# Block attention: chores in smaller pieces at 144 places per phase instead of 48, dependent VectorE operations apart

## The chip, the cores and the metric

The kernel runs on one core of one Trainium2 chip. A core has five engines, each with its own queue of instructions: TensorE (matmuls, transposes, and weight loads that overlap them), VectorE, ScalarE, GpSimd and SyncE (transfers). They meet through semaphores. The metric is the device time of one execution in microseconds (us); lower is better.

## The reference

Three residual blocks on x of shape 4 x 512 x 256, with a mixture-of-experts block used twice. The change touches the third alone, block attention (`_L0_attn_b_ref`), run with 32 heads of 8 values and blocks of 32 keys:

```python
q, k = (_rope(q), _rope(k))
kmean = k.reshape(B, NC, C, H, D).mean(axis=2)
gate = jnp.einsum('bshd,bnhd->bhsn', q, kmean)
gate = jnp.where(future[None, None], NEG, gate)
gate = jnp.where(self_blk[None, None], -NEG, gate)
_, topk_idx = jax.lax.top_k(gate, TOPK)          # 4 blocks for each query and head
scores = jnp.einsum('bshd,bthd->bhst', q, k) * scale
scores = jnp.where(allowed, scores, NEG)         # chosen block and not in the future
p = jax.nn.softmax(scores, axis=-1)
o = jnp.einsum('bhst,bthd->bshd', p, v)
g = (hidden_states @ Wg1.T @ Wg2.T).reshape(B, S, H, D)
rms = jax.lax.rsqrt(jnp.mean(o * o, axis=-1, keepdims=True) + EPS)
o = o * rms * o_norm_weight * jax.nn.sigmoid(g)
return o.reshape(B, S, H * D) @ Wo.T
```

## The kernel before, in words

The program runs latent attention with experts, then block attention, then the experts again. Block attention works on halves: one batch element (512 tokens, four tiles of 128) and 16 of its 32 heads. Eight halves give eight score phases, written out by `chain`: two in the opening, four in a loop that is run twice with two each, two in the closing, with short phases around them that only make or only finish.

A score phase has 48 steps (`STEPS`): 8 pairs of heads by 6 pieces (`FILL1`). In a step TensorE does a **first pass** (scores of one piece into one of two banks, L1490 and L1492), VectorE takes the row **maximum** from the bank (L1813). A first pass waits until the maximum of two steps ago is done. Ten steps later (`LAG`) come the **second pass** (scores again, transposed, with the maximum as extra rows, L1521 and L1525), the **exponential** on ScalarE (L1687), and the **values** (L1542). When a pair's six maxima are there, VectorE splits them in two parts (`split_maximum`, L1824 and L1825), TensorE turns them (`turn_maximum`, L1502) and ScalarE copies them into the queries (`keep_maximum`, L1671).

Beside the steps each phase has **chores**, which make the next half ready and finish the last one. For each tile i of the next half, with places counted from `START[i]`: TensorE projects (`project`, L1438); VectorE rotates (L1741 to L1743); GpSimd adds (L1909); VectorE splits into bf16 parts (`split`, L1753 and L1754); GpSimd builds the rows (L1919 to L1928); TensorE makes block means and gates (L1449, L1450, L1454); VectorE masks them, finds the greatest with MAX8 (`greatest`, L1772 to L1781), marks the chosen ones and writes the selection row (`choose`, L1790 to L1802); TensorE turns the rows in four parts f = 0 to 3 through one bank, T1 (`turn_rows`, L1475); ScalarE copies each part out (`keep_keys`, L1651, `keep_queries`, L1656). The last half's finish: turn and normalize values (`turn` L1551, `normal` L1835 and L1836), squares on GpSimd (L1942), mean square on VectorE (L1867, L1868), four powers on GpSimd (`PROOT`, L1947), the product with them and with the gate on VectorE (L1872, L1875), the output projection (`add_project`, L1573) and its addition to x (L1863). One phase in two also makes the layer norm of a batch element (L1881 to L1891).

The order is written out by a table: `START = [0, 10, 20, 31]` and a list of steps for each chore (`ROWS = [8, 10, 13, 14]` and so on). Each engine's program is a loop over the 48 steps in which a chore is written where its step comes up; an engine runs its queue strictly in that order, and a wait holds up all that stands behind it.

`Links` (L50) makes a dependent pair of VectorE operations safe: the first raises a semaphore and VectorE waits for it at once, ahead of the second:

```python
self.n += 1
ins.then_inc(self.sem, 1)
self.eng.wait_ge(self.sem, self.turned + self.n)
```

## Time and profile before

| | us |
|---|---|
| median of 3 runs | 1179.92 (1166.38 to 1182.57) |
| the profiled execution | 1179.78, span 1178.0 |
| TensorE busy | 894.2 (76%) |
| VectorE busy | 762.0 (65%) |
| ScalarE busy | 638.4 (54%) |
| GpSimd busy | 489.4 (42%) |

The profile is of one execution. PE is TensorE's matmuls and PEld its weight loads, DVE is VectorE, ACT is ScalarE, POOL is GpSimd. L1813 is line 1813 of the kernel. A row of a timeline has start, duration, engine, line, operation, output and inputs, and the count; in brackets is the idle time ahead of it and who ended that. The granted clock (PEclk) is a share of TensorE's full 2.4 GHz; 0.50 is 1.2 GHz. The eight score phases lie between 412 and 968 us.

### The profile page before, as it was taken

How to read it: one execution, taken by the hardware profiler on the slowest of the kernel's cores; microseconds unless marked ns; L12 is line 12 of the kernel's file. 1: busy time of each engine (PE TensorE's matmuls, PEld its weight loads, DVE VectorE, ACT ScalarE, POOL GpSimd, SP SyncE). 2: the span in 40 equal slices, each digit the busy share in tenths (PEclk: the TensorE clock that was granted, in tenths of full speed). 3: DMA queues.
4: the chain of work that ended last, by engine and by line, in shares of the span. 5: the costliest groups of instructions: out<-in, count | busy, mean ns of one | idle time of the engine just before them, and what ended most of it. 6: DMA issues, size and time to landing. Idle time of an engine off the chain costs nothing. (4 is left out here: it accounts for less than half of the span.)

```text
span 1178.0 us, 22424 instructions
## 1 busy us (share of the span) xinstructions
PE 894.2 (76%) x6745; PEld 600.3 (51%) x6808; DVE 762.0 (65%) x3662; ACT 638.4 (54%) x1204; POOL 489.4 (42%) x608
## 2 busy tenths in 40 slices
PE   3578895699616588888889878888888893698970
PEld 2356564388503345555455545455455551657860
DVE  2989967243452478687886867877778861463342
ACT  2354552168503456777676756677777771125860
POOL 1444434351553333263461634635347044146244
PEclk9688988799856689999999998999999996588995
DMA  8900000529530000000000000000000000517854
GB/s 255 285 1 1 2 1 19 192 79 321 178 91 1 1 1 1 1 2 1 2 1 2 2 3 1 2 1 2 3 1 2 1 2 1 161 58 262 287 171 134
DMA packets 70655, 74.62 MB, mean 63 GB/s; under 512 B 6905, under 2 KB 66434, under 8 KB 70530
## 3 DMA queue, kind: packets, MB, share of 16 engines
q1 hardware_dynamic: 64386, 56.33, 14.9%
q0 software_dynamic: 6144, 16.79, 4.5%
q8 instruction: 59, 0.97, 0.3%
q14 instruction: 66, 0.54, 0.2%
HBM read 38.23 MB, written 34.87 MB: 62 GB/s over the span
## 5 line engine op out<-in xcount | busy, mean ns | idle before, releaser
L1813 DVE TENSOR_REDUCE b_negmax<-b_bank 128x1 f32<-128x384 f32 (+3 forms) x384 | 225.6, 594 | 117.8 <-PE b_bank L1492 111.9
L1687 ACT ACTIVATE b_PT<-b_bank 128x512 f32<-128x512 f32 x320 | 189.4, 598 | 107.2 <-PE b_bank L1525 105.3
L1490 PE MATMUL b_bank<-b_KT,b_QT 128*128 128x128 bf16 (+3 forms) x453 | 113.4, 299 | 28.0 <-DVE b_negmax L1813 24.7
L1909 POOL TENSOR_TENSOR b_rot<-b_rotA,b_rotB 128x256 f32<-128x256 f32 x32 | 23.2, 726 | 254.5 <-DVE b_rotB L1743 248.6
L1521 PE MATMUL b_bank<-b_QT,b_KT 128*128 128x128 bf16 (+2 forms) x508 | 122.6, 304 | 1.1 <-ACT b_PT L1687 0.5
L1475 PE MATMUL b_bank<-b_identb,b_rows 128*128 128x128 bf16 x1024 | 83.8, 228 | 50.5 <-ACT b_QT L1656 21.7
L507 DVE COPY f_w_now<-f_w 128x512 f32 x124 | 54.4, 439 | 86.8 <-PE f_bank L355 43.3
L1475 PEld LDWEIGHTS b_bank<-b_identb,b_rows 128*128 128x128 bf16 x1024 | 65.4, 102 | 84.1 <-issue 28.7
L1490 PEld LDWEIGHTS b_bank<-b_KT,b_QT 128*128 128x128 bf16 x512 | 45.6, 101 | 106.1 <-DVE b_negmax L1813 65.6
L1947 POOL TENSOR_TENSOR b_rms<-b_ms,minus_half 128x16 f32<-128x16 f32 x32 | 92.7, 2904 | 15.4 <-DVE b_ms L1868 15.4
L1492 PE MATMUL b_bank<-b_identb,b_tri 128*128 128x128 bf16 (+1 forms) x384 | 92.7, 241 | 5.0 <-DVE b_negmax L1813 1.3
L547 POOL DMA_INDIRECT sorted_x<-f_h,f_index x64 | 64.3, 1005 | 70.7 <-DVE f_index L484 52.1
L1542 PE MATMUL b_bank<-b_PT,b_VA 128*32 128x512 f32 (+3 forms) x1024 | 88.4, 441 | 0.0
L1651 ACT ACTIVATE b_KT<-b_bank 128x1024 bf16<-128x1024 bf16 x64 | 65.5, 1023 | 37.3 <-PE b_bank L1475 37.3
L1525 PE MATMUL b_bank<-b_tri,b_identb 128*128 128x256 bf16 (+1 forms) x320 | 81.4, 254 | 0.2
L1438 PE MATMUL b_bank<-b_WT,hT 128*128 128x512 f32 x128 | 78.1, 698 | 4.4 <-PEq L89 2.9
L1656 ACT ACTIVATE b_QT<-b_bank 128x1024 bf16<-128x1024 bf16 x64 | 65.7, 1026 | 27.8 <-PE b_bank L1475 27.5
L1671 ACT ACTIVATE b_QT<-b_bank 4x1024 bf16<-4x1024 f32 x64 | 65.0, 1016 | 4.7 <-PE b_bank L1502 3.2
L558 POOL DMA_INDIRECT f_h<-sorted_y,f_index x32 | 31.5, 985 | 66.2 <-DMA sorted_y<-f_xs 57.0
L1797 DVE MATCH_REPLACE8 b_mk<-b_find,b_gm 128x16 f32<-128x16 f32 x384 | 56.3, 158 | 0.0
L1521 PEld LDWEIGHTS b_bank<-b_QT,b_KT 128*128 128x128 bf16 x512 | 42.5, 99 | 23.6 <-issue 2.8
L997 POOL TENSOR_TENSOR f_xs<-f_xs,a_top 128x1024 f32<-128x1024 f32 x16 | 30.9, 1933 | 48.2 <-DVE a_topd L910 48.2
(271 smaller groups left out, 2125.7 us busy)
## 6 DMA issues: line engine op xcount, KB each, us to landing
f_xs<-sorted_x SPq DMA_DIRECT2D x28, 512.0 KB, 8.0
sorted_y<-f_xs SPq DMA_DIRECT2D x28, 512.0 KB, 7.2
sorted_x<-zeros SPq DMA_DIRECT2D x14, 512.0 KB, 6.1
f_w<-in_L_ffn_Wrt_up_dram SPq DMA_DIRECT2D x32, 128.0 KB, 2.9
f_w<-in_L_ffn_Wrt_down_dram SPq DMA_DIRECT2D x32, 128.0 KB, 3.0
x<-ttn_a_hidden_states_dram SPq DMA_DIRECT2D x4, 512.0 KB, 5.4
out_dram<-x SPq DMA_DIRECT2D x4, 512.0 KB, 4.6
f_xs<-sorted_x SPq DMA_DIRECT2D x4, 384.0 KB, 9.7
```

Source lines behind the costliest of these rows:

```text
L1438: mm = pe.matmul(T0, hT[:, c, i * P:(i + 1) * P], WT[:, c, other, :, :].rearrange("p n o -> p (n o)"), start=(c == 0), stop=(c == DC - 1))
L1475: mm = pe.transpose(turned[:, k * P:(k + 1) * P], rows[:, 8 * f + k, :], identb[:, :])
L1490: pe.matmul(o[:, k, :], QT[:, 2 * p + a, i * P:wd], KT[:, 2 * p + a, 0:wd], start=(k == 0), stop=True, skip_group_check=True)
L1492: pe.matmul(o[:, :, P * i:wd], tri[:, :], identb[:, None, :].broadcast_to([P, len(heads), P]), start=False, stop=True, skip_group_check=Tr ...
L1521: pe.matmul(o, K[:, 2 * q + a, j * P:(j + 1) * P], Q[:, 2 * q + a, j * P:T], start=(len(at) == 1), stop=True, skip_group_check=True)
L1525: pe.matmul(o, identb[:, :], tri[:, None, :].broadcast_to([P, len(at), P]), start=False, stop=True, skip_group_check=True).then_inc(s_s2, 1)
L1542: mm = pe.matmul(V0[32 * s:32 * s + 32, j * P:T], VA[:, j, hd * NV:hd * NV + 32], PT[:, r0[s // 2] + s % 2, AT[j]:AT[j] + T - P * j], star ...
L1651: act.activation(KTn[:, 8 * f:8 * f + 8, i * P:(i + 1) * P], turned.rearrange("p (k t) -> p k t", k=8), ACT.Copy).then_inc(s_tk, 1)
L1656: act.activation(QTn[:, 8 * f:8 * f + 8, i * P:(i + 1) * P], turned.rearrange("p (k t) -> p k t", k=8), ACT.Copy).then_inc(s_tqs, 1)
L1687: act.activation(PT[:, r0:r0 + len(heads), c0:c0 + wd], bank[:, sbank[(N2 * p + n) % 2], 0:wd * len(heads)].rearrange("p (h w) -> p h w", ...
L1813: dve.tensor_reduce(negmax[:, p % 2, i, heads[0]:heads[0] + len(heads)], bank[:, rbank[n % 2], 0:wd * len(heads)].rearrange("p (h w) -> p ...
L1947: pool.tensor_tensor(rms[:, k * HH:(k + 1) * HH], ms[:, k * HH:(k + 1) * HH], minus_half[:, 0:1].broadcast_to([P, HH]), ALU.pow).then_inc( ...
```

## The change

The loops of all four engines run over k in 0 to 143, three places to a step (`GRAIN`), instead of over 48 steps u. The first pass and the maximum stand at a step's first place, the second pass and the exponential at its second (s == 1), and every chore has a place of its own in a new table. Some chores are cut: the projection of a tile into four matmuls of 256 columns instead of two of 512, the match operations into four groups of 4 instead of 5, 6 and 5, the gate mask apart from the MAX8, output projection, addition to x and layer norm by tile, the product with powers and gate in halves. `Links` gets `mark` and `after`: most dependent VectorE pairs have the second half at a later place, with other work between. The semaphore s_og counts two per phase instead of one. The arithmetic is the same.

```diff
+    def mark(self, ins):
         self.n += 1
         ins.then_inc(self.sem, 1)
-        self.eng.wait_ge(self.sem, self.turned + self.n)
+        return self.turned + self.n
+
+    def after(self, mark):
+        self.eng.wait_ge(self.sem, mark)
...
-            START = [0, 10, 20, 31]
+            GRAIN = 3
+            START = [0, 30, 63, 96]
...
-            ROWS = [8, 10, 13, 14]
+            ROWS = [25, 32, 39, 43]
...
-                    mm = pe.matmul(T0, hT[:, c, i * P:(i + 1) * P],
-                                   WT[:, c, other, :, :].rearrange("p n o -> p (n o)"),
-                                   start=(c == 0), stop=(c == DC - 1))
+                    mm = pe.matmul(T0[:, g * 2 * P:(g + 1) * 2 * P], hT[:, c, i * P:(i + 1) * P],
+                                   WT[:, c, other, 2 * g:2 * g + 2, :].rearrange("p n o -> p (n o)"),
+                                   start=(c == 0), stop=(c == DC - 1), skip_group_check=True)
...
-                for u in range(STEPS):
+                for k in range(GRAIN * STEPS):
+                    u, s = k // GRAIN, k % GRAIN
                     p, n = u // N1, u % N1
-                    if w.score:
+                    if s == 0 and w.score:
                         first_pass(p, n)
-                    if n == TMAX and (w.score if p else w.finish):
+                    if k % (GRAIN * N1) == TMAX and (w.score if p else w.finish):
                         turn_maximum(p - 1)
                     q, m = behind(u)
-                    if m < N2 and (w.finish if q < 0 else w.score):
+                    if s == 1 and m < N2 and (w.finish if q < 0 else w.score):
                         second_pass(q, m)
...
-                    link(dve.tensor_copy(hi, rot[:, :, :]))
+                    if part == 0:
+                        dve.wait_ge(s_rot, t + 1)
+                        if above(t):
+                            dve.wait_ge(s_cp, t)
+                        held["hi"] = link.mark(dve.tensor_copy(hi, rot[:, :, :]))
+                        return
+                    link.after(held["hi"])
                     dve.tensor_tensor(rest[:, :, :], rot[:, :, :], hi, ALU.subtract).then_inc(s_lo, 1)
...
-                    if w.finish and u == OG[0]:
-                        dve.wait_ge(s_rms, (w.qf + 1) * NT)
-                        o = Od.rearrange("p i h e -> p (i h) e")
-                        link(dve.tensor_tensor(o, o, rms[:, :, None].broadcast_to([P, NT * HH, HDB]), ALU.mult))
+                    if w.finish and k in OG[0:2]:
+                        j = OG.index(k)
+                        dve.wait_ge(s_rms, w.qf * NT + 2 * j + 2)
+                        o = Od[:, 2 * j:2 * j + 2].rearrange("p i h e -> p (i h) e")
+                        r = slice(2 * j * HH, (2 * j + 2) * HH)
+                        held["og", j] = link.mark(dve.tensor_tensor(o, o, rms[:, r, None].broadcast_to([P, 2 * HH, HDB]), ALU.mult))
```

The places that the text below speaks of, in steps before and in places after: rows of tile i turned at 8, 10, 13, 14 and now 25, 32, 39, 43; keys kept at 9, 11 and 27, 33; queries kept at 14, 15 and 39, 44; place_values at 14 and 34; keep_maximum at 2 of each 6 steps and 7 of each 18 places; rotation 2 and 5; split 4 and 9, 12; means 4 and 13; gates 6 and 21; MAX8 7, 8 and 21 (mask), 24, 25; matches 9, 10, 11 and 26 to 35; squares 17 and 42; mean square 18 and 55, 56; powers 19, 22, 28, 33 and 58, 59, 80, 91; products with powers and gate 37, 39 and 97, 104, 112, 114; normal 28 and 85, 87.

ScalarE, loop body, around the keeping of tile 0's queries (L1656 before, L1665 after; L1638 and L1640 keep values, L1671 and L1680 are keep_maximum, L1646 place_values, L1687 and L1696 the exponential). Before:

```order
L1668 REGISTER_ALU
L1671 ACTIVATE b_QT<-b_bank 4x1024
L1655 REGISTER_ALU
L1656 ACTIVATE b_QT<-b_bank 128x8x128
L1643 REGISTER_ALU
L1646 ACTIVATE b_VA<-b_vhold 128x16x8
L1677 REGISTER_ALU
L1687 ACTIVATE b_PT<-b_bank 128x2x256
L1655 REGISTER_ALU
L1656 ACTIVATE b_QT<-b_bank 128x8x128
```

and after:

```order
L1664 REGISTER_ALU
L1665 ACTIVATE b_QT<-b_bank 128x8x128
L1686 REGISTER_ALU
L1696 ACTIVATE b_PT<-b_bank 128x512
L1677 REGISTER_ALU
L1680 ACTIVATE b_QT<-b_bank 4x1024
L1686 REGISTER_ALU
L1696 ACTIVATE b_PT<-b_bank 128x2x256
L1664 REGISTER_ALU
L1665 ACTIVATE b_QT<-b_bank 128x8x128
```

The first copy of the queries has moved ahead of keep_maximum, and one more exponential stands between the two copies.

GpSimd, loop body, from the squares (L1942 before, L1988 after) through tile 2's rotation (L1909, L1955); the powers are L1947 and L1993. Before:

```order
L1942 TENSOR_TENSOR b_sq<-b_O 128x512
L1947 TENSOR_TENSOR b_rms<-b_ms,minus_half 128x16
L1903 REGISTER_ALU
L1908 ISA
L1909 TENSOR_TENSOR b_rot<-b_rotA,b_rotB 128x256
L1910 CAST b_rows<-b_onehot 128x16x16
L1947 TENSOR_TENSOR b_rms<-b_ms,minus_half 128x16
L1919 TENSOR_TENSOR b_tock<-b_unit 128x1
```

and after, to the next powers:

```order
L1993 TENSOR_TENSOR b_rms<-b_ms,minus_half 128x16 x2
L1949 REGISTER_ALU
L1954 ISA
L1955 TENSOR_TENSOR b_rot<-b_rotA,b_rotB 128x256
L1956 CAST b_rows<-b_onehot 128x16x16
L1965 TENSOR_TENSOR b_tock<-b_unit 128x1
L1966 CAST b_third<-b_rest 128x32x8
L1968 TENSOR_TENSOR b_third<-b_rest,b_third 128x32x8
L1970 TENSOR_TENSOR b_tock<-b_unit 128x1
L1971 COPY b_rows<-b_third 128x16x3x24
L1974 COPY b_rows<-b_third 128x16x24 x3
L1993 TENSOR_TENSOR b_rms<-b_ms,minus_half 128x16 x2
```

The second power has moved from between the rotation and the rows to a place ahead of the rotation.

VectorE, loop body, at a tile's split into a bf16 part and the rest (L1753 and L1754 before, L1764 and L1767 after; L63 and L66 are the wait of `Links`, L1813 and L1831 the maximum, L1846 the second half of `split_maximum`). Before:

```order
L1810 REGISTER_ALU
L1813 TENSOR_REDUCE b_negmax<-b_bank 128x2
L1753 CAST b_third<-b_rot 128x32x8
L63 REGISTER_ALU
L1754 TENSOR_TENSOR b_rest<-b_rot,b_third 128x256
L1810 REGISTER_ALU
```

and after:

```order
L1764 CAST b_third<-b_rot 128x32x8
L66 REGISTER_ALU
L1846 TENSOR_TENSOR b_mrow<-b_negmax,b_mrow 128x4x2
L1828 REGISTER_ALU
L1831 TENSOR_REDUCE b_negmax<-b_bank 128x2
L66 REGISTER_ALU
L1767 TENSOR_TENSOR b_rest<-b_rot,b_third 128x256
```

Two other operations now stand between the cast and the subtraction that needs it.

## Rows read from the trace of the kernel before

**Rows 1.** The page's part 1: busy us, share of the span, instructions.

```profile
PE 894.2 (76%) x6745; PEld 600.3 (51%) x6808; DVE 762.0 (65%) x3662; ACT 638.4 (54%) x1204; POOL 489.4 (42%) x608
```

**Rows 2.** Stretches: from:to, length, busy us of each engine, granted clock, DMA.

```profile
412.00:923.00 511.00, 438.18 (x3847) 259.81 (x3902) 396.13 (x1901) 353.50 (x541) 227.57 (x341) 0.97 0.01 2
923.00:968.00 45.00, 42.80 (x398) 24.48 (x404) 35.11 (x80) 34.12 (x54) 14.00 (x9) 1.00 0.01 2
781.00:851.00 70.00, 61.01 (x556) 36.23 (x564) 55.24 (x267) 50.47 (x78) 33.84 (x49) 1.00 0.01 2
851.00:923.00 72.00, 62.83 (x561) 37.79 (x568) 55.90 (x268) 50.98 (x78) 33.83 (x49) 0.98 0.01 1
```

**Rows 3.** Waits of TensorE, 412 to 923 us: total, times, longest.

```profile
PE b_bank L1490 <- DVE b_negmax L1813: 24.4, 35, 1.5
PE b_bank L1475 <- ACT b_QT L1656: 19.5, 22, 1.6
PE b_bank L1475 <- POOL b_rows L1925: 12.1, 14, 1.1
PE b_bank L1475 <- DVE b_rows L1802: 3.9, 7, 0.6
```

**Rows 4.** Timeline: one first and second pass, and tile 0's queries.

```profile
786.40 0.38 PE L1490 MATMUL b_bank<-b_KT,b_QT 128*128 128x512 bf16 x1
...
786.99 0.38 PE L1573 MATMUL b_bank<-b_WoT,b_OgT 128*128 128x256 f32 x1
...
801.31 1.02 ACT L1656 ACTIVATE b_QT<-b_bank 128x1024 bf16<-128x1024 bf16 x1
...
802.39 0.62 PE L1475 MATMUL b_bank<-b_identb,b_rows 128*128 128x128 bf16 x8 [1.58 <-ACT b_QT L1656]
```

**Rows 5.** Waits of all engines, 412 to 923 us.

```profile
ACT b_PT L1687 <- PE b_bank L1525: 94.6, 117, 4.5
```

**Rows 6.** Stretches around tile 0's wait in the phase from 851; columns of rows 2.

```profile
870.90:873.20 2.30, 0.72 (x9) 0.64 (x10) 0.74 (x3) 2.28 (x4) 0.05 (x1) 0.99 0.03 7
873.30:876.50 3.20, 2.98 (x15) 2.31 (x15) 1.82 (x6) 1.66 (x3) 2.51 (x6) 0.50 0.00 0
```

**Rows 7.** Timeline: GpSimd around squares and powers, TensorE at tile 2's rows.

```profile
807.09 1.04 POOL L1942 TENSOR_TENSOR b_sq<-b_O 128x512 f32<-128x512 f32 x1
...
816.66 2.91 POOL L1947 TENSOR_TENSOR b_rms<-b_ms,minus_half 128x16 f32<-128x16 f32 x1
819.53 0.20 POOL L1919 TENSOR_TENSOR b_tock<-b_unit 128x1 f32<-128x1 f32 x1
...
822.30 0.39 PE L1475 MATMUL b_bank<-b_identb,b_rows 128*128 128x128 bf16 x4 [0.94 <-POOL b_rows L1925]
```

**Rows 8.** Timeline of VectorE: tile 3's split, and its chores to the selection row.

```profile
833.76 0.29 DVE L1753 CAST b_third<-b_rot 128x256 bf16<-128x256 f32 x1
834.08 0.42 DVE L1754 TENSOR_TENSOR b_rest<-b_rot,b_third 128x256 f32<-128x256 f32 x1
834.42 0.41 DVE L1813 TENSOR_REDUCE b_negmax<-b_bank 128x2 f32<-128x256 f32 x1
...
835.69 0.72 DVE L1872 TENSOR_TENSOR b_O<-b_O,b_rms 128x512 f32<-128x512 f32 x1
...
837.01 0.41 DVE L1776 TENSOR_TENSOR b_gm<-b_bank,b_past 128x256 f32<-128x256 f32 x1
...
839.16 0.67 DVE L1875 TENSOR_TENSOR b_O<-b_O,b_gate 128x512 f32<-128x512 f32 x1
...
845.17 0.42 DVE L1802 SCALAR_TENSOR_TENSOR b_rows<-b_mk,b_notself 128x256 bf16<-128x256 f32 x1
```

**Rows 9.** Groups by line: matmuls 781 to 851 us, loads 412 to 923.

```profile
L1438 PE MATMUL b_bank<-b_WT,hT 128*128 128x512 f32 x16 | 8.3, 604 | 0.0
L1573 PE MATMUL b_bank<-b_WoT,b_OgT 128*128 128x256 f32 x8 | 2.1, 380 | 0.0
L1438 PEld LDWEIGHTS b_bank<-b_WT,hT 128*128 128x128 f32 x112 | 18.2, 203 | 4.7 <-issue 2.6
```

More of the change, by code:

```diff
@@ L1898, in gpsimd_part @@
                 Od = Os[:, other]
[L1900 to L1901 removed]
+                for k in range(GRAIN * STEPS):
+                    if (i := due(w, k, PROT)) is not None:
                         t = w.qm * NT + i
```

382 lines of the change are left out of this document (205 added, 177 removed).

## The prediction

> **What bounds the kernel now.** I read the page first, then stretches, then waits. The page gives TensorE as the busiest engine, 894.2 us of 1178.0 [rows 1]. The table of stretches [rows 2] cuts out what the change touches. In the seven phases from 412 to 923 us, which carry chores beside the attention steps, TensorE is busy 438.2 of 511 us, VectorE 396.1, ScalarE 353.5: all lean on one another, TensorE most. The eighth phase (923 to 968) has the same 48 steps and almost no chores; TensorE is busy 42.8 of 45 there. So undisturbed it runs at 95%, beside chores at 86%. Its idle time in the seven phases, 72.8 us or 10.4 a phase, is the most that new places can give back; its work stays.
>
> The view of waits, TensorE alone, says what ends that idle time [rows 3]: VectorE's maximum 24.4 us, ScalarE's copy of the turned queries 19.5, GpSimd's rows 12.1, VectorE's selection row 3.9, and smaller ones. All before 412 and after 1000 keeps its work.
>
> **ScalarE's copy (19.5 us).** The transposes turn_rows f=3 need bank T1 back, which keep_queries(0) empties. Before, ScalarE has keep_maximum, keep_queries(0), place_values and an exponential in step 14, and TensorE turns f=2 in step 13, f=3 in step 14. In the timeline [rows 4] the copy runs from 801.31 to 802.33, and the transposes start at 802.39 after 1.58 us of idleness. There are 22 such waits. After, the copy stands ahead of keep_maximum and of that step's exponential (rows of ScalarE above). f=2 is at place 39, f=3 at 43; between them TensorE has a second pass, a first pass and a second pass. A first and a second pass together take 0.59 us (786.40 to 786.99) [rows 4], so three take some 0.9 to 1.0, and for tile 0 the maximum's turn and the means come on top. The copy takes 1.02. So tile 0's wait, the long one, goes; tiles 1 to 3 keep 0.1 to 0.5 each, some 0.8 us a phase. I take 14 us saved, bounds 8 and 19.5. Late next would be the exponential behind the copy; TensorE needs it two second passes on, and ScalarE idles 94.6 us waiting for score matmuls [rows 5], which covers it.
>
> **The clock.** After such a wait the granted clock is 0.50 for 3.2 us (873.3 to 876.5), where it was 0.99 before [rows 6]; the phase from 781 with the same wait has 1.00 throughout [rows 2]. By the view of stretches four phases have such a dip. The price: that phase took 70 us, its twin from 851 with a dip 72 [rows 2]. Between 0 and 2 us each; I take 1, so 4 us, and they go with the wait.
>
> **GpSimd's rows (12.1 us).** For tiles 2 and 3 the row building stood behind a power of 2.91 us [rows 7]: it starts at 816.66, the chain from tock to the key rows follows from 819.53, and TensorE idles 0.94 us until 822.30, when they are there; the chain thus takes 2.8. After, powers stand in pairs, two ahead of the rotation of tile 2, two behind its rows (rows of GpSimd above). The pair takes 5.8 us and must be over when tile 2's rotation is ready, at about place 71; it starts at about 57. A place is a third of a step, now 70/48/3 = 0.49 us, so 14 places are 6.8 us. It fits with a microsecond over. I take 11 us, bounds 0 (the rotation is late instead) and 12.1.
>
> **VectorE (24.4 + 3.9 us).** First, dependent pairs: 24 to 26 stand back to back in a phase, some 22 of them are placed apart (the last match and its selection row stay neighbours). In the trace [rows 8] L1754 starts 0.03 us after its L1753 has ended (833.76 + 0.29), while the independent L1813 behind it starts at 834.42, 0.08 before L1754 ends. So a pair placed apart gives back 0.12 us: 2.6 us a phase, 18 over seven; lower bound 0. That is VectorE's time; only what TensorE waits for counts. Second, the chores' sum stays. From the gate mask to the selection row of tile 3 VectorE works from 837.01 to 845.59 [rows 8], 8.6 us; five maxima are in it, and L1875 (0.67), one normal and one split of the maximum, which stand there by chance of the table, some 1.5 together. That leaves 7.1 us for places 21 to 35 of any tile, five steps, which last 7.3 us now and 6.9 if I am right. So there VectorE stays short of time and TensorE will still wait; two banks of scores let it run two steps ahead, which hides most. The two products amid tile 3's chores, 0.72 and 0.67 us (L1872, L1875) [rows 8], are halved and stand ahead of its gate mask now. Against this, 29 us less of other waits bring TensorE sooner to the same maxima. Bounds: 15 us less, 12 more. I take 4 less.
>
> The Trainium skill speaks against this term: "VectorE: DVE Perf Modes", section "The DRAIN you can't avoid", says that the pipe is emptied after every operation and that a semaphore between two operations costs nothing extra; by it placing pairs apart gives nothing and the sum would be 4 us higher. The rows at the pairs differ by 0.12 us and decide for me.
>
> **What is added.** (1) project is four matmuls of 256 columns instead of two of 512. In the phase from 781 eight of 512 take 8.3 us, four of 256 (L1573) 2.1 [rows 9]: 1.04 against 2 x 0.53, 0.02 more each, 56 of them: 1 us. With them go 56 more weight loads at 0.33 us (18.2 for 56) [rows 9]; if nothing hid them, 18 us. L1573's price has its loads beside it, so I take 1. (2) Some consumers now stand at their producer's very place: the gate mask with the gates matmul at 21, keep_maximum with turn_maximum at 25, normal at 85 behind the turn at 84, and x's third addition at 18, two places ahead of the product at 20. keep_maximum stays behind the same exponential in ScalarE's queue, so it starts at most some 0.2 us later. On VectorE each holds up the maxima queued behind it for 0.1 to 0.8 us, which TensorE meets two steps on. About ten a phase with 0.05 coming through: 4 us over seven phases, bounds 0 and 12.
>
> **The sum.** Saved: 14 + 4 + 11 + 4, and 1 in 968 to 1000, where half the normalization now runs beside the last powers, 34. Lost: 1 + 4. Net 29. The profiled execution took 1179.78 us (span 1178.0), the median of the runs is 1179.92, so no correction: 1151. TensorE would idle some 6.4 us a phase in place of 10.4.
>
> **The rivals.**
> A. Handed to VectorE: TensorE comes sooner to the scarce maxima and waits there. For it: VectorE is busy 55.24 of 70 us [rows 2], and short of time in the steps worked out above. Against: 18 us given back by the pairs. Price: half of the 29 us taken from ScalarE, clock and GpSimd returns as first passes waiting for the maximum, and VectorE's own 4 fall away: 1180 - 14.5 - 1 + 5 = 1169. Chance 0.18.
> B. Everything works: 18 + 4 + 12 + 15 + 1 - 1 = 49, so 1131. Chance 0.17.
> C. Pairs save nothing (4) and the projection's loads are half exposed (8 more): 1163. Chance 0.10.
> D. Slower, by GpSimd's queue. The squares (1.04 us) wait for normal at 51 and stand behind tile 1's rows [rows 7]; VectorE stops in the mean square at 55 until they are done, and again in split at 72 if the two powers hold up the rotation; behind a stopped VectorE stands every maximum, and after two steps TensorE stops too. What goes beyond the slack counts in full in seven phases. It decides from 29/7 = 4.1 us a phase on; two powers late (5.8) give 1151 + 41 = 1192. Against: before, the squares also stood right behind tile 1's rows, and I find a microsecond of slack, not four missing. Chance 0.05.
> E. The places do not act, since waits come from data and not from order: 1180. Against: rows 4 and 7 show the order as cause. Chance 0.05.
> The forecast itself: 0.45, with its own range 1141 to 1161.
>
> **Numbers.** Faster by over 2% means under 1156.3; 2% is about what a measurement of this kernel can tell from no change. Three quarters of the forecast's 0.45 lie below it, B wholly, a little of C: 0.53. Within 2%: the rest of the forecast, A, C, E and half of D: 0.42. Slower by 2% (over 1203.5) needs D at more than the price above or something I do not see: 0.05. The range reaches from B to A: 1131 to 1171.
>
> **What would show it.** After: TensorE waiting for the copy of the queries (L1665) 3 to 8 us in the seven phases and for GpSimd's rows under 2; no halved clock there but at the loop's turn near 700; a full phase 66 to 68 us, the one without chores 44 to 45; waits for the maximum 15 to 30 us; the projection's line 8 to 9 us a phase. It is wrong if the maxima take over the waits (A), if gaps appear at the projection's loads (C), or if VectorE idles ahead of the mean square or the split for GpSimd (D).

## The result and the profile after

| kernel | median, us | lowest to highest, 4 runs | ratio, 95% interval |
|---|---|---|---|
| before | 1177.01 | 1166.38 to 1182.57 | |
| changed | 1116.86 | 1115.96 to 1123.29 | 0.951 (0.945 to 0.958) |

The change makes the kernel faster by some 5%, about twice the gain that was forecast (1151), and the time lies under the range (1131 to 1171).

The profiled execution of the changed kernel took 1123.29 us (span 1121.5), the longest of its four; that of before took 1179.78. By the first and last maxima of the score phases in the two traces, the seven phases with chores lost 58.3 us (511.0 before, 452.7 after), the eighth 0.3 and what follows 1.0; the opening took 3.1 more. Together that is the 56.5 us between the two spans. Line numbers are now those of the changed kernel: L1831 is the maximum, L1501 and L1503 a first pass, L1532 and L1536 a second pass, L1486 the turned rows, L1665 ScalarE's copy of the turned queries, L1680 its `keep_maximum`, L1696 the exponential, L1971 GpSimd's key rows, L1449 the projection.

The page's part 1 of the changed kernel, the counterpart of [rows 1]:

```profile
PE 887.8 (79%) x6873; PEld 616.6 (55%) x6936; DVE 754.0 (67%) x3678; ACT 628.2 (56%) x1204; POOL 489.8 (44%) x608
```

The view of stretches, columns as in [rows 2]: the seven phases, the eighth, one full phase with chores:

```profile
415.00:868.00 453.00, 429.33 (x3964) 270.84 (x4018) 388.89 (x1914) 343.89 (x543) 227.94 (x341) 0.99 0.01 2
868.00:912.00 44.00, 42.90 (x394) 23.61 (x400) 33.71 (x81) 33.58 (x54) 14.00 (x9) 1.00 0.01 2
739.00:804.00 65.00, 62.28 (x579) 38.89 (x584) 55.87 (x271) 49.89 (x79) 33.94 (x49) 1.00 0.01 2
```

TensorE's idle time in the seven phases fell from 72.8 to 23.7 us, 49 of the 58; its busy time fell by 8.9. (Both traces miss some 50 records of first passes that other runs here have, so both idle times are uncertain by some us; the lengths of the phases are not.) Beside chores it now is busy 95% of the time, as in the phase without chores.

TensorE's waits from 415 to 868 us (total, times, longest), the counterpart of [rows 3]:

```profile
PE b_bank L1532 <- ACT b_PT L1696: 4.5, 13, 0.5
...
PE b_bank L1503 <- DVE b_negmax L1831: 2.4, 8, 0.6
PE b_bank L1486 <- ACT b_QT L1665: 2.1, 7, 0.3
...
PE b_bank L1501 <- DVE b_negmax L1831: 2.0, 7, 0.5
...
PE b_bank L1486 <- POOL b_rows L1971: 0.6, 1, 0.6
PE b_bank L1486 <- DVE b_rows L1812: 0.6, 2, 0.3
```

The maximum (waits at both lines of a first pass) went from 25.3 us, 24.4 of [rows 3] and 0.9 at L1492, to 4.4, the copy from 19.5 to 2.1, GpSimd's rows from 12.1 to 0.6, the selection row from 3.9 to 0.6. The longest single wait among them was 1.6 us and is 0.6. The surprise is the maximum: its wait was forecast to stay nearly whole.

The timeline of the changed kernel at tile 0's queries, the counterpart of [rows 4]:

```profile
756.61 0.61 PE L1486 MATMUL b_bank<-b_identb,b_rows 128*128 128x128 bf16 x8
...
757.29 1.04 ACT L1665 ACTIVATE b_QT<-b_bank 128x1024 bf16<-128x1024 bf16 x1
...
758.20 0.63 ACT L1696 ACTIVATE b_PT<-b_bank 128x512 f32<-128x512 f32 x1
...
758.62 0.61 PE L1486 MATMUL b_bank<-b_identb,b_rows 128*128 128x128 bf16 x8
...
758.85 1.02 ACT L1680 ACTIVATE b_QT<-b_bank 4x1024 bf16<-4x1024 f32 x1
```

The copy ends at 758.33; the transposes that need its bank follow at 758.62 with no wait shown in brackets. `keep_maximum` (L1680) comes behind both the copy and an exponential.

The timeline of GpSimd, the counterpart of [rows 7], with the line of VectorE that gives the rotation its last input:

```profile
765.93 5.78 POOL L1993 TENSOR_TENSOR b_rms<-b_ms,minus_half 128x16 f32<-128x16 f32 x2 [1.54 <-DVE b_ms L1899]
...
771.30 0.28 DVE L1753 TENSOR_TENSOR b_rotB<-b_bank,b_table 128x128 f32<-128x128 f32 x1
...
771.74 0.73 POOL L1955 TENSOR_TENSOR b_rot<-b_rotA,b_rotB 128x256 f32<-128x256 f32 x1
...
774.51 0.19 POOL L1965 TENSOR_TENSOR b_tock<-b_unit 128x1 f32<-128x1 f32 x1 [1.71 <-DVE b_rest L1767]
```

The two powers end at 771.71, 0.13 us after the rotation's last input is there (771.58), and tile 2's rotation starts 0.03 us later. So the pair doesn't quite fit: it holds the rotation up by a tenth of a microsecond, in this phase as in the four other full ones (0.10 to 0.23). GpSimd then idles 1.71 us for VectorE, so no power stands in the rows' way.

The timeline of VectorE at a split, the counterpart of the first lines of [rows 8]:

```profile
758.26 0.28 DVE L1764 CAST b_third<-b_rot 128x256 bf16<-128x256 f32 x1
758.46 0.55 DVE L1831 TENSOR_REDUCE b_negmax<-b_bank 128x1 f32<-128x384 f32 x1
...
758.92 0.41 DVE L1767 TENSOR_TENSOR b_rest<-b_rot,b_third 128x256 f32<-128x256 f32 x1
```

A maximum stands between the halves. It starts 0.08 us before the cast ends, and the subtraction 0.09 before the maximum ends.

### The profile page after: what moved, and what is told of

It reads as the page before. It is cut to its first block and busy times, and to the rows that moved or that the text cites. A ratio compares the mean times of both kernels' runs of the same rounds, so it can differ in the third digit from the quotient of the medians.

```text
span 1121.5 us, 22717 instructions
## 1 busy us (share of the span) xinstructions
PE 887.8 (79%) x6873; PEld 616.6 (55%) x6936; DVE 754.0 (67%) x3678; ACT 628.2 (56%) x1204; POOL 489.8 (44%) x608
## 5 line engine op out<-in xcount | busy, mean ns | idle before, releaser
L1831 DVE TENSOR_REDUCE b_negmax<-b_bank 128x1 f32<-128x384 f32 (+3 forms) x384 | 225.2, 592 | 66.7 <-PE b_bank L1503 64.4
L1696 ACT ACTIVATE b_PT<-b_bank 128x512 f32<-128x512 f32 x320 | 188.8, 606 | 55.1 <-PE b_bank L1536 51.4
L1532 PE MATMUL b_bank<-b_QT,b_KT 128*128 128x128 bf16 (+2 forms) x508 | 121.2, 300 | 5.3 <-ACT b_PT L1696 4.7
L1501 PE MATMUL b_bank<-b_KT,b_QT 128*128 128x128 bf16 (+3 forms) x453 | 111.7, 294 | 6.4 <-issue 2.9
L1955 POOL TENSOR_TENSOR b_rot<-b_rotA,b_rotB 128x256 f32<-128x256 f32 x32 | 23.2, 725 | 198.9 <-DVE b_rotB L1753 198.7
L1486 PE MATMUL b_bank<-b_identb,b_rows 128*128 128x128 bf16 x1024 | 83.9, 228 | 20.6 <-POOL b_rows L1971 8.2
L1503 PE MATMUL b_bank<-b_identb,b_tri 128*128 128x128 bf16 (+1 forms) x384 | 91.5, 238 | 8.4 <-issue 2.7
L1993 POOL TENSOR_TENSOR b_rms<-b_ms,minus_half 128x16 f32<-128x16 f32 x32 | 92.2, 2902 | 8.8 <-DVE b_ms L1899 8.8
L1553 PE MATMUL b_bank<-b_PT,b_VA 128*32 128x512 f32 (+3 forms) x1024 | 95.1, 444 | 0.2
L1501 PEld LDWEIGHTS b_bank<-b_KT,b_QT 128*128 128x128 bf16 x512 | 47.7, 101 | 85.5 <-DVE b_negmax L1831 50.1
L1449 PE MATMUL b_bank<-b_WT,hT 128*128 128x256 f32 x256 | 88.8, 442 | 2.9 <-PEq L95 2.9
L1486 PEld LDWEIGHTS b_bank<-b_identb,b_rows 128*128 128x128 bf16 x1024 | 65.9, 103 | 43.7 <-ACT b_QT L1665 11.8
L1665 ACT ACTIVATE b_QT<-b_bank 128x1024 bf16<-128x1024 bf16 x64 | 66.5, 1038 | 33.4 <-PE b_bank L1486 32.9
L1680 ACT ACTIVATE b_QT<-b_bank 4x1024 bf16<-4x1024 f32 x64 | 65.0, 1016 | 29.5 <-PE b_bank L1513 28.7
L1536 PE MATMUL b_bank<-b_tri,b_identb 128*128 128x256 bf16 (+1 forms) x320 | 80.6, 252 | 0.7 <-ACT b_PT L1696 0.5
L1660 ACT ACTIVATE b_KT<-b_bank 128x1024 bf16<-128x1024 bf16 x64 | 65.5, 1023 | 20.3 <-PE b_bank L1486 20.0
L1532 PEld LDWEIGHTS b_bank<-b_QT,b_KT 128*128 128x128 bf16 x512 | 43.5, 98 | 24.5 <-ACT b_PT L1696 10.9
L1449 PEld LDWEIGHTS b_bank<-b_WT,hT 128*128 128x128 f32 x256 | 45.3, 214 | 15.4 <-issue 6.8
```

Source lines behind the costliest of these rows:

```text
L1449: mm = pe.matmul(T0[:, g * 2 * P:(g + 1) * 2 * P], hT[:, c, i * P:(i + 1) * P], WT[:, c, other, 2 * g:2 * g + 2, :].rearrange("p n o -> p ...
L1486: mm = pe.transpose(turned[:, k * P:(k + 1) * P], rows[:, 8 * f + k, :], identb[:, :])
L1501: pe.matmul(o[:, k, :], QT[:, 2 * p + a, i * P:wd], KT[:, 2 * p + a, 0:wd], start=(k == 0), stop=True, skip_group_check=True)
L1503: pe.matmul(o[:, :, P * i:wd], tri[:, :], identb[:, None, :].broadcast_to([P, len(heads), P]), start=False, stop=True, skip_group_check=Tr ...
L1532: pe.matmul(o, K[:, 2 * q + a, j * P:(j + 1) * P], Q[:, 2 * q + a, j * P:T], start=(len(at) == 1), stop=True, skip_group_check=True)
L1536: pe.matmul(o, identb[:, :], tri[:, None, :].broadcast_to([P, len(at), P]), start=False, stop=True, skip_group_check=True).then_inc(s_s2, 1)
```

## The experiments

Theories: **pairs** (dependent operations apart give VectorE time back that TensorE feels), **places** (each queue's order takes a wait from TensorE: copy, powers, maxima), **cut** (the smaller projection matters, for better or worse). Two bases are used. *From the changed kernel* one part is put back. *From the old table* means the new code with every place at three times its old step, so that one part of the new table can be put in. Waits are TensorE's over the seven phases of each kernel; times are medians, with the ratio to the kernel before that ran beside it.

### Is it the table at all? (`coarse`)

```diff
-    START = [0, 30, 63, 96]
+    START = [0, 30, 60, 93]
...
-    KQ = [39, 44]
+    KQ = [42, 45]
...
-    SPLIT = [9, 12]
+    SPLIT = [12, 12]
...
-            if s == 1 and m < N2 and (w.finish if q < 0 else w.score):
+            if s == 0 and m < N2 and (w.finish if q < 0 else w.score):
```

> The changed code with the old table: every chore three times its old step number, second pass and exponential back at a step's first place, the halves of each dependent pair and the parts of a cut chore at one place (the projection stays cut in four, the match groups are 4, 8 and 4). It tells whether the places carry the gain at all. If they do: 1175 to 1180 us, as before, with TensorE idle about 10 us in a phase and 20 to 30 us of waits for the maximum. If the cut instructions themselves or the new code's form were the cause, it would be near 1117. A result of 1185 or more would say that the cut projection costs time by itself.

Measured: 1172.3, ratio 0.995 (0.992 to 0.998). Its waits:

```profile
PE b_bank L1501 <- DVE b_negmax L1831: 24.9, 38, 1.4
PE b_bank L1486 <- ACT b_QT L1665: 19.3, 21, 1.6
PE b_bank L1486 <- POOL b_rows L1971: 11.8, 14, 1.1
PE b_bank L1486 <- DVE b_rows L1812: 3.6, 7, 0.9
```

These are [rows 3] again within 0.5 us. The rewritten code with its marks and smaller matmuls brings half a per cent; the rest of the 60 us is in the numbers of the table.

### VectorE's places put back (`dve_coarse`)

```diff
-    ROT = 5
-    SPLIT = [9, 12]
-    KMEAN = 17
-    GR = [21, 24, 25]
-    CHO = [26, 27, 31, 32, 34, 35]
-    NORM = [85, 87]
+    ROT = 6
+    SPLIT = [12, 12]
+    KMEAN = 15
+    GR = [21, 21, 24]
+    CHO = [27, 27, 30, 30, 33, 33]
+    NORM = [87, 87]
...
-    MS = [55, 56]
-    OG = [97, 104, 112, 114]
-    LNS = [22, 26, 27, 47]
-    LNH = [84, 91, 93, 99]
-    SMAX = [17, 19]
+    MS = [54, 54]
+    OG = [111, 112, 117, 118]
+    LNS = [39, 40, 41, 41]
+    LNH = [78, 79, 80, 81]
+    SMAX = [17, 17]
```

> The changed kernel with VectorE's chores alone back at three times their old steps and their pairs back to back; TensorE, ScalarE and GpSimd keep the new places. Theory P or S: the waits for the maximum come back, 20 us or more, and the time is 1140 to 1155 (what I had forecast for the whole change, 1151). Theory O: the maximum's waits stay under 8 us and the time under 1125.

Measured: 1147.98, ratio 0.974 (0.971 to 0.977), 31 us more than the changed kernel. The first of its waits:

```profile
PE b_bank L1501 <- DVE b_negmax L1831: 22.9, 35, 1.2
```

The whole wait for the maximum is back, with the copy's (2.2) and the rows' (1.5) still gone. So VectorE's own table takes that wait away; it does not go because the others went.

### Only the pairs put together again (`pairs_together`)

```diff
-    SPLIT = [9, 12]
+    SPLIT = [12, 12]
...
-    CHO = [26, 27, 31, 32, 34, 35]
-    NORM = [85, 87]
+    CHO = [27, 27, 31, 32, 35, 35]
+    NORM = [87, 87]
...
-    MS = [55, 56]
+    MS = [56, 56]
...
-    LNS = [22, 26, 27, 47]
+    LNS = [22, 27, 27, 47]
...
-    SMAX = [17, 19]
+    SMAX = [19, 19]
```

> The changed kernel with the first half of each dependent VectorE pair moved to the place of the second (split at 12, split of the maximum at 19, normal at 87, mean square at 56, find copy and last match beside what needs them, layer norm at 27); all else as in the changed kernel. Theory P: 0.12 us for each of 22 pairs in seven phases is 18 us of VectorE's time, most of it seen by TensorE: 1130 to 1137. Theory S or O: 1117 to 1122. The gap between dependent instructions (0.03 us after the end instead of 0.08 before it) should be back in the trace.

Measured: 1133.35, ratio 0.961 (0.958 to 0.965), 16 us more. A split in its timeline, and its waits:

```profile
782.81 0.28 DVE L1764 CAST b_third<-b_rot 128x256 bf16<-128x256 f32 x1
783.13 0.42 DVE L1767 TENSOR_TENSOR b_rest<-b_rot,b_third 128x256 f32<-128x256 f32 x1
783.47 0.55 DVE L1831 TENSOR_REDUCE b_negmax<-b_bank 128x1 f32<-128x384 f32 x1
```

```profile
PE b_bank L1501 <- DVE b_negmax L1831: 4.0, 11, 0.9
PE b_bank L1553 <- DVE b_O L1860: 3.3, 7, 0.6
PE b_bank L1513 <- DVE b_mrow L1846: 3.0, 10, 0.4
PE b_bank L1465 <- DVE b_kmean L1777: 2.5, 6, 0.6
```

The dependent subtraction starts 0.04 us after the cast's end, the independent maximum 0.08 before the subtraction's. The 0.12 us a pair of [rows 8] is there again, and nearly as much as it makes, 16 of 18 us, reaches the end. It arrives as many short waits for several results of VectorE (`O`, maximum's row, mean), not as one wait for the maximum: TensorE's waits for VectorE are 15.9 us in sum, 5.0 in the changed kernel. The edit also moves first halves up to three places later; what that alone costs was not tried.

### Only the lumps put back (`bunched_apart`)

The halves stay apart, but the gates' reduction, the selection, the gated products and the normalization stand close together again.

```diff
-    GR = [21, 24, 25]
-    CHO = [26, 27, 31, 32, 34, 35]
+    GR = [21, 21, 24]
+    CHO = [26, 27, 30, 30, 33, 33]
...
-    OG = [97, 104, 112, 114]
-    LNS = [22, 26, 27, 47]
-    LNH = [84, 91, 93, 99]
+    OG = [111, 112, 114, 115]
+    LNS = [39, 40, 42, 47]
+    LNH = [84, 85, 86, 88]
```

> The changed kernel with its pairs apart, but VectorE's chores in lumps as before: mask and 8 MAX8 together, 8 matches together, the products with powers and gate at 111 to 115, the layer norm's four normalizations close together. VectorE's whole table is worth 31 us (1148), pairs apart 16 of it (1133 without). If spreading is the other 15: 1129 to 1134. If the pairs were the main thing and the remainder came from both together: 1119 to 1124.

Measured: 1136.25, ratio 0.964 (0.960 to 0.968), 19 us more:

```profile
PE b_bank L1501 <- DVE b_negmax L1831: 10.2, 14, 1.1
PE b_bank L1503 <- DVE b_negmax L1831: 4.7, 10, 1.1
```

The wait for the maximum is 14.9 in place of 4.4 us. Spreading the same work gives as much as the pairs; 16 and 19 make 35, against the 31 of `dve_coarse`. The stretches of the seven phases, `pairs_together` first, tell the two apart:

```profile
413.00:879.00 466.00, 439.72 (x4015) 270.82 (x4016) 399.68 (x1912) 344.23 (x542) 227.75 (x341) 0.99 0.01 2
```

```profile
415.00:881.00 466.00, 431.54 (x3961) 269.93 (x4017) 388.73 (x1913) 345.27 (x542) 229.12 (x341) 0.99 0.01 2
```

With its pairs together VectorE is busy 399.7 us, 10.8 more than in the changed kernel (388.9): operations that overlapped their neighbours no longer do. In lumps it is busy as long as in the changed kernel, and only the order of its work differs.

### ScalarE's order put back (`act_undo`)

```diff
-    KQ = [39, 44]
+    KQ = [43, 45]
...
-    PLACE = 34
+    PLACE = 43
```

> The changed kernel with ScalarE's copy of the first queries at place 43, behind keep_maximum, instead of 39, and place_values at 43: the order of before. Theory order: the waits for the copy come back, 12 to 19 us over seven phases, with the longest 1 us and more, and with them up to four stretches of halved clock: 1129 to 1138. If the copy only fills time that other waits would fill: under 1123.

Measured: 1156.66, ratio 0.982 (0.978 to 0.985), 40 us more. The first waits, ScalarE's copy in the timeline and the transposes behind it:

```profile
PE b_bank L1486 <- ACT b_QT L1665: 29.7, 21, 1.7
PE b_bank L1501 <- ACT b_QT L1665: 3.9, 4, 1.1
```

```profile
781.61 1.02 ACT L1680 ACTIVATE b_QT<-b_bank 4x1024 bf16<-4x1024 f32 x1
782.65 1.02 ACT L1665 ACTIVATE b_QT<-b_bank 128x1024 bf16<-128x1024 bf16 x1
```

```profile
783.73 0.62 PE L1486 MATMUL b_bank<-b_identb,b_rows 128*128 128x128 bf16 x8 [1.60 <-ACT b_QT L1665]
```

`keep_maximum` is again right ahead of the copy, and TensorE waits 1.60 us (1.58 in [rows 4]). The waits for the copy are 33.6 us at both lines, 3.2 in the changed kernel and 19.5 in [rows 3]: with little other waiting this order costs more than it did before, and more than the 12 to 19 expected.

### GpSimd's powers put back (`pool_undo`), the cut undone (`unsplit`)

```diff
-    OG = [97, 104, 112, 114]
+    OG = [97, 113, 112, 114]
...
-    PROOT = [58, 59, 80, 91]
+    PROOT = [58, 72, 84, 105]
```

> The changed kernel with the powers as before: the second between tile 2's rotation and its rows, the fourth between tile 3's, the second half of VectorE's product with them one place behind the fourth. In the kernel before that order cost TensorE 12.1 us of waits for GpSimd's rows. Theory order: the waits for b_rows come back, 8 to 12 us, and the time is 1125 to 1129. Theory data (the rows were late since the phase as a whole was late): no more than 3 us, under 1121.

Measured: 1124.05, ratio 0.954 (0.951 to 0.957), 7 us more; TensorE waits 8.9 us for the rows again (0.6 in the changed kernel), 13 times, up to 1.2. A difference of 7 us lies within the intervals of the two ratios (0.951 to 0.957 and 0.945 to 0.958); the waits do not.

```diff
-    PROJ = [0, 1, 3, 4]
+    PROJ = [1, 4]
...
-            mm = pe.matmul(T0[:, g * 2 * P:(g + 1) * 2 * P], hT[:, c, i * P:(i + 1) * P],
-                           WT[:, c, other, 2 * g:2 * g + 2, :].rearrange("p n o -> p (n o)"),
-                           start=(c == 0), stop=(c == DC - 1), skip_group_check=True)
+            mm = pe.matmul(T0, hT[:, c, i * P:(i + 1) * P],
+                           WT[:, c, other, :, :].rearrange("p n o -> p (n o)"),
+                           start=(c == 0), stop=(c == DC - 1))
```

> The changed kernel with the projection as before, two matmuls of 512 columns at places 1 and 4 instead of four of 256. I had priced the cut at 1 us from the rows of 256 columns, with 18 us as the bound from the exposed weight loads; TensorE's busy time of that line went from 62.9 to 73.7 us in the seven phases. If the busy time is real, this is 1106 to 1112 us. If the loads are hidden and the busy time only counts overlaps, 1114 to 1119; if the smaller pieces let first passes through in time, more than 1119.

Measured: 1116.36, ratio 0.948 (0.945 to 0.950), the changed kernel's time within the intervals. The groups by line over the seven phases (415 to 868 us and 413 to 864.5), the changed kernel first:

```profile
L1449 PE MATMUL b_bank<-b_WT,hT 128*128 128x256 f32 x224 | 73.7, 413 | 0.0
```

```profile
L1449 PE MATMUL b_bank<-b_WT,hT 128*128 128x512 f32 x112 | 63.0, 644 | 0.8 <-issue 0.8
```

The line's busy time differs by 10.7 us and the kernel's by nothing that can be measured. The ends of matmuls are modelled and overlap their neighbours', so such a difference is no price.

### TensorE's own places put back (`tensor_old`, `start_old`)

```diff
-    PROJ = [0, 1, 3, 4]
-    MEANS = 13
-    GATES = 21
-    ROWS = [25, 32, 39, 43]
-    VAL = [59, 62, 63, 67]
-    TURN = 84
+    PROJ = [0, 0, 3, 3]
+    MEANS = 12
+    GATES = 18
+    ROWS = [24, 30, 39, 42]
+    VAL = [60, 66, 66, 69]
+    TURN = 81
...
-    ADD = [1, 9, 16, 20]
+    ADD = [6, 7, 15, 16]
```

> The changed kernel with TensorE's chores alone at three times their old steps (projection, means, gates, rows, values, turn, output projection); the second pass keeps its new place, and the three other engines all of theirs. act_dve left 1156 us with VectorE's and ScalarE's new tables and TensorE's old one, start and second pass; so TensorE's side is worth some 30 us in all, of which second_first_km gives the second pass 14. If the chores' places carry the rest: 1128 to 1135, with waits for b_kmean, b_mrow or the maximum up. If they carry nothing: 1117 to 1120, and the rest lies in START or GpSimd.

Measured: 1174.11, ratio 0.997 (0.996 to 0.999), 57 us more. Chores of TensorE moved by at most two steps, none added, take the whole gain back, where at most 18 us had been expected:

```profile
PE b_bank L1486 <- ACT b_KT L1660: 21.2, 33, 0.9
PE b_bank L1486 <- ACT b_QT L1665: 15.5, 21, 1.0
PE b_bank L1465 <- DVE b_kmean L1777: 10.7, 21, 0.9
PE b_bank L1486 <- DVE x L1892: 6.4, 5, 1.3
...
PE b_bank L1501 <- DVE b_negmax L1831: 3.8, 11, 0.8
```

Three of the waits are for things that [rows 3] do not show: the copy of the keys (L1660), the mean (L1777) and x (L1892). By the table the second turned rows stand at 30 in place of 32, three places behind the copy of the keys at 27 instead of five, and the gates at 18, one place behind the mean at 17 instead of four. The maximum hardly appears. The three other engines keep the places that were fitted to TensorE's new ones, so the 57 us are the price of margins that no longer hold, and not what TensorE's new places are worth by themselves.

`start_old` moves the start of tiles 2 and 3 alone:

```diff
-    START = [0, 30, 63, 96]
+    START = [0, 30, 60, 93]
```

> The changed kernel with START as before, 0, 30, 60, 93 instead of 0, 30, 63, 96: tiles 2 and 3 begin one step earlier, everything else keeps its place behind a tile's start. What is then late is the overlap with the normal at 85 and 87 and the products at 97 to 114. If the new starts carry part of what VectorE won: 1125 to 1135 with waits for the maximum over 8 us. If not: within 3 us of 1117.

Measured: 1127.16, ratio 0.959 (0.956 to 0.962), 10 us more, with waits for the selection row 5.2, the maximum 5.0 and the key rows 4.1 us. One step later for tile 2 gives it room behind the two powers: in `start_old` its rotation starts 1.1 to 1.2 us after its last input is there, in the changed kernel 0.2.

### The second pass one place earlier (`second_first`, `second_first_km`)

The step's second pass and exponential at its first place (the same edit in two lines, of which one is shown), as in the old code, in the otherwise changed kernel; then the same with TMAX and KM at 6 in place of 7.

```diff
-            if s == 1 and m < N2 and (w.finish if q < 0 else w.score):
+            if s == 0 and m < N2 and (w.finish if q < 0 else w.score):
```

> The changed kernel with the second pass and its exponential at a step's first place, right behind the first pass as before, instead of the second place. If the stagger gives VectorE its maximum earlier relative to TensorE's chores, undoing it costs 3 to 8 us, with waits for the maximum up; if it is only form, within 2 us of 1117.

> Like second_first (1146 us, 22.9 us of waits for keep_maximum), with turn and keep_maximum one place earlier (6 instead of 7), so that on ScalarE the copy stands ahead of the exponential at 24 again, as in the changed kernel, and not behind it. If the loss was that one exponential in ScalarE's queue: the wait for b_QT L1680 falls under 4 us and the time is 1117 to 1125, and then the second pass at a place of its own is worth under 8 us. If the place of the second pass itself matters to VectorE or ScalarE: 1135 or more.

Measured: 1146.13, ratio 0.972 (0.969 to 0.976), and 1131.24, ratio 0.962 (0.958 to 0.965): 29 and 14 us more. The first wait of each:

```profile
PE b_bank L1532 <- ACT b_QT L1680: 22.9, 27, 1.4
```

```profile
PE b_bank L1532 <- ACT b_QT L1680: 9.0, 14, 0.9
```

With the exponential a place earlier, `keep_maximum` at 7 falls behind it and the second pass that needs it waits. One place ahead repairs half of this; 1131 lies between the two outcomes expected. The waits for the maximum stay under 3 us in both, so the second pass's place does not hold VectorE's term.

### One part put into the old table (`coarse_pairs`, `coarse_pairs2`, `dve_fine`, `act_only`, `act_only2`, `act_dve`)

`coarse_pairs` sets each pair's second half a step later and leaves `turn_maximum` at 3; `coarse_pairs2` has SPLIT at 9 and 12, the last match at 33 again and `turn_maximum` (TMAX) at 6, behind the second half at 18.

```diff
-    SPLIT = [12, 12]
+    SPLIT = [12, 15]
...
-    CHO = [27, 27, 30, 30, 33, 33]
-    NORM = [84, 84]
+    CHO = [26, 27, 30, 30, 33, 36]
+    NORM = [84, 87]
...
-    MS = [54, 54]
+    MS = [54, 57]
...
-    SMAX = [15, 15]
+    SMAX = [15, 18]
```

> The run before (old table) with one thing more: the second half of each dependent VectorE pair stands one step later, behind the next maximum (split, split of the maximum, normal, mean square, find copy, last match, layer norm). Theory P (idle VectorE time between dependent operations was what TensorE waited for): the waits for the maximum fall from some 25 us to under 12, and the time to 1150 to 1160. Theory S (the spreading of the chores over VectorE's steps matters): at most 5 us, 1172 to 1178. Theory O (VectorE was late because ScalarE's and GpSimd's order had held TensorE and its products up): no change here either.

> The old table (run coarse, 1172 us) with pairs apart once more, but with what the first try made late put right: split at 9 and 12 instead of 12 and 15, so that GpSimd gets the rest as early as before, and turn_maximum and keep_maximum at 6 of 18 places, one step behind the second half of the maximum's split. If the pairs are what VectorE lacked: waits for the maximum at 8 to 12 us instead of 25, the wait for b_mrow gone, 1152 to 1160 us. If the first try was slow for a reason of its own (waits simply move on through the chain), it stays at 1172 or above.

Measured: 1201.84, ratio 1.019 (1.015 to 1.023), slower than before, and 1165.91, ratio 0.990 (0.987 to 0.993). The first waits of `coarse_pairs`:

```profile
PE b_bank L1513 <- DVE b_mrow L1846: 31.9, 28, 1.5
PE b_bank L1486 <- ACT b_QT L1665: 25.2, 27, 1.6
PE b_bank L1486 <- POOL b_rows L1971: 18.7, 26, 1.3
```

The maximum's row, now a step later, is asked for at its old place: a wait of 31.9 us where `coarse` has 1.1. Placing a pair apart without moving its consumer costs 30 us; with the consumer moved it gives 6.

`dve_fine` puts VectorE's new table in (the rotation and the product with powers stay where their inputs need it, TMAX is 6), `act_only` the early copy (KQ 39, PLACE 34), `act_only2` also KV 8 in place of 9, `act_dve` both.

> The old table with VectorE's whole new table (pairs apart and chores spread over the places) and the turn of the maximum one step later; TensorE, ScalarE and GpSimd else as of old. In the changed kernel VectorE's table is worth 31 us. If the parts add: 1141. If they only pay together: the waits for the maximum fall to under 10 us but those for the copy stay at 20 and grow, 1155 to 1165.

```diff
-    KQ = [42, 45]
+    KQ = [39, 45]
...
-    PLACE = 42
+    PLACE = 34
```

> The old table (run coarse, 1172 us) with ScalarE's first copy of the queries at place 39 instead of 42, behind the transposes it empties, and place_values at 34; nothing else. Taking this order out of the changed kernel cost 40 us. If the parts simply add, this gives 1172 - 40 = 1132. If they only pay together, since VectorE fills the time that the copy leaves free (my rival A at work), the waits for the copy vanish, those for the maximum rise from 25 to 35 us or more, and the time is 1155 to 1165.

> Like act_only (1167 us; its waits for the copy fell from 19.3 to 4.0 but 16.5 us of waits for keep_values came up, which the copy had been put ahead of), with keep_values one place earlier, ahead of the copy. If that new wait was all that stood against the gain: both waits under 5 us and 1150 to 1158. If VectorE's limit takes what ScalarE gives: 1162 to 1168 with waits for the maximum above 28 us.

> The old table with both: VectorE's new table (dve_fine, 1166 alone) and ScalarE's copy with keep_values ahead of it (act_only2). TensorE's chores and GpSimd's powers stay at old places. If the gains only come together, this is 1130 to 1145, far under the sum of the two single gains of some 7 us each; if TensorE's own table is the missing part, it stays above 1150 with over 15 us of waits for VectorE.

| into the old table | median | ratio, 95% | maximum | copy | largest new wait |
|---|---|---|---|---|---|
| nothing (`coarse`) | 1172.3 | 0.995 (0.992 to 0.998) | 24.9 | 19.3 | |
| `dve_fine` | 1165.58 | 0.989 (0.986 to 0.993) | 17.7 | 21.7 | maximum's row 6.5, mean 6.2 |
| `act_only` | 1166.59 | 0.990 (0.987 to 0.993) | 23.3 | 4.0 | sigmoid (L1649) 16.5 |
| `act_only2` | 1159.3 | 0.984 (0.980 to 0.988) | 23.2 | 4.6 | none over 2.4 |
| `act_dve` | 1155.92 | 0.980 (0.976 to 0.984) | 17.9 | 4.0 | mean 5.7, maximum's row 5.4 |

In `act_only` the copy's wait went as it should and this one came, which cost all but 6 us of it:

```profile
PE b_bank L1460 <- ACT b_sig L1649: 16.5, 14, 1.5
```

One place for the values (KV 8) took it away again and the order of the copy then gave 13 us, near the forecast's 14. VectorE's table gives 7 here, or 3 beside the copy, which is no more than the intervals allow for nothing, against 31 in the changed kernel.

### A way to beat both (`take_later`)

A chore of ScalarE, `TAKE`, two places later, meant to free the exponential (the 4.5 us at L1532):

```diff
-    TAKE = 69
+    TAKE = 71
```

> A try at a better kernel. The changed kernel with ScalarE's copy of the values (take) at 71 instead of 69, behind the copy of the queries at 69 and the exponential at 70. It should remove the 0.30 us wait at tile 1's rows and the 0.46 us wait for an exponential at step 37, which come in each full phase, 0.8 us by seven phases: 1111 to 1115 against 1117. If those waits only move on to the turn of the values: 1116 to 1119.

Measured: 1123.04, ratio 0.954 (0.951 to 0.957): 6 us more, which the intervals do not tell from nothing, the wait still 5.1 (4.5 before this edit), and 2.4 for `keep_maximum` beside it. The 1111 to 1115 hoped for did not come: the changed kernel is not improved by this.

## Why the prediction was right or wrong

The direction and the order of the gains were right; the size of one term was wrong by most of the miss. The seven phases lost 58.3 us; the working had 28 for them and 29 in all.

| term | forecast | measured before to after |
|---|---|---|
| ScalarE's copy | 14, bounds 8 and 19.5 | 19.5 to 2.1: 17 |
| clock | 4 | five stretches fewer, about 8 by estimate |
| GpSimd's rows | 11 | 12.1 to 0.6: 11.5 |
| VectorE's maximum and selection row | 4, bounds -12 and 15 | 29.2 (with the 0.9 at L1492) to 5.0: 24 |
| projection cut | -1 | 0 (`unsplit`) |
| waits at one place | -4 | not where it was looked for: -4.5 at the second pass for an exponential (L1532) |

On VectorE the hold-up behind a producer that the last row priced stood at the rotation, right behind the projection's last place: L1751 waits 9.6 us for L1449, none before. The working did not name it.

**The step that failed is VectorE's "I take 4 less", with its bound of "15 less".** It measured 24. The working had the right material: 0.12 us a pair, 18 us of VectorE's time over seven phases, and the products out of tile 3's stretch. It then held that there "VectorE stays short of time and TensorE will still wait", from the sum of work in the stretch: 7.1 us for 6.9 of room. After, that stretch lasts from 792.17 to 799.40, 7.2 us in place of 8.6:

```profile
792.17 0.41 DVE L1785 TENSOR_TENSOR b_gm<-b_bank,b_past 128x256 f32<-128x256 f32 x1
...
798.97 0.42 DVE L1812 SCALAR_TENSOR_TENSOR b_rows<-b_mk,b_notself 128x256 bf16<-128x256 f32 x1
```

So the length of the stretch was forecast well, in part by luck: it holds a normalization and a split of the maximum, which the 7.1 left out, and four maxima in place of five. What it means for TensorE was not: before, 8.6 us of work stood in 7.3 of room, 1.3 too many, and now 7.2 in five steps of a phase of 64.7 us, or 6.7 of room, 0.5 too many. The working called both "short of time" and left 24 of the 28.3 us standing, although the excess had shrunk by more than half and two banks of scores lie between. That this excess is what sets the wait is argued from tile 3 of one phase; what the runs show is the price of the two parts: `pairs_together` (16), `bunched_apart` (19), and `dve_coarse` (31) for the whole. The Trainium skill ("VectorE: DVE Perf Modes", "The DRAIN you can't avoid") measures that a semaphore between two operations costs nothing extra, and by that pairs apart would give nothing; 1133.35 against 1116.86 decides against it here. The same section adds that a next operation that is not held starts earlier, and with that the 0.08 us of overlap in the rows agree.

**The clock** was mis-sized. Once its phases are under way (from 417.4 us), the changed kernel has halved clock only at 424.2 and at the loop's turn (673.4), where the view of stretches gives:

```profile
423.50:427.50 4.00, 3.38 (x20) 2.12 (x18) 3.48 (x14) 3.12 (x3) 2.10 (x4) 0.59 0.02 4
672.50:677.50 5.00, 5.00 (x22) 3.36 (x22) 1.22 (x3) 1.13 (x2) 0.00 (x0) 0.66 0.01 3
```

Before, five of the seven phases had such a stretch behind tile 0's wait, where four were counted, and all five are gone. At [rows 6]'s 2.98 us of matmuls at 0.50, half of which full clock saves, five give 7.5, an estimate; TensorE's busy time fell by 8.9. That they went with the copy's wait, as the working had it, is not shown: `act_undo` has seven waits of 1.60 to 1.66 us at tile 0 again, but behind one of them alone (713.3) the clock is halved.

**The copy and the powers** were right in mechanism, and in size within 3 us; tiles 1 to 3 keep 2.1 us in seven phases, where 0.8 in each was forecast. The microsecond of slack for the two powers was not there: they end 0.10 to 0.23 us after the rotation's input. That this cost next to nothing is luck: with tiles 2 and 3 a step earlier it is 1.1 to 1.2 us, and the kernel 10 slower (`start_old`). VectorE never waited for GpSimd at the split, and once, for 0.4 us, at the mean square.

**The rivals.** A, handed to VectorE (0.18): refuted, the maximum's waits fell. B, everything works (0.17, 1131): the nearest; its VectorE term of 15 was the bound, and too low as well. C: refuted on both counts. D: its condition was met by a tenth of a microsecond and its price did not come; but `coarse_pairs` at 1201.84 shows that a table of this kind can end slower, by a consumer left where it was. E, places do not act: refuted by `coarse` and every undo.

**The form of the sum.** Taken out of the changed kernel, the parts cost 57 (TensorE's chores), 40 (copy), 31 (VectorE), 29 (second pass), 10 (starts), 7 (powers), the last two with some 8 us of uncertainty each: 174 us for a gain of 60. Put singly into the old table, two of them give 7 and 13. An account that fits both: a wait is paid by TensorE at whichever producer is latest, and a margin that one wait covered is paid as soon as that wait goes. `act_only` shows this for one pair (the sigmoid's 16.5 us), `coarse_pairs` for another; that it holds for all of the 174 is argued. I summed waits of [rows 3] as if each new place kept the margins of all others; the new table had been fitted so that they hold, and the working gave that no term.

**Open.** In `dve_fine` and `act_dve` some 18 us of waits for the maximum stay with VectorE's places new. None of `tensor_old` (3.8), `second_first` (2.9) and `start_old` (5.0) brings them back when put back alone, nor does `pool_undo` (4.6), so which combination of the rest frees them is not settled; no combination was tried. ScalarE's places other than the copy's and `keep_maximum`'s were never put back.

## What to carry over

In a kernel whose queues follow a table of places, look for every moved operation at the margin to each producer and consumer, since moves of one to nine places (a place is 0.45 us) cost 10 to 57 us here, and the new code with the old table differs by half a per cent from the first program. To judge a part, take it out of the finished version; put alone into the old one it shows only what the next wait lets through. On an engine that is busy 86% of the phases beside the bounding one, dependent neighbours are worth separating, and lumps of its work are worth spreading (19 us here).

## What was not expected of the hardware

- 0.12 us between dependent neighbours on VectorE, in some 22 pairs a phase, came through as 16 us of the kernel's time, almost one to one, although VectorE is busy only 86% of the seven phases.
- 56 matmuls of 512 columns and 112 of 256 (the rows count two records for each) give the same kernel time (1116.36 and 1116.86), and the 56 additional weight loads cost nothing, while the line's busy time reads 10.7 us apart.
- Idle time in short waits did not by itself lower TensorE's clock. `tensor_old` idles 78.7 of 505 us in its phases, more than the kernel before, in waits of up to 1.3 us but for one of 2.4 at the loop's turn, and after the first 3 us its clock is at the full 2.4 GHz but for one stretch (421.3 to 424.7). Behind a wait of 1.6 us at tile 0's rows it fell to 1.2 GHz (0.50) in five phases of seven before and in one of seven in `act_undo`.
